# The last two routed experts in two halves of the sequences, the first two pairs of the linear attention inside the second half, one pair after another in the top-2 stage, wide router logits

## The chip, the cores and the metric

The kernel runs on one core of a Trainium2 chip. The metric is the device time of one execution in microseconds (us), from the first instruction to the last.

## The reference

Two layers work on x, 16 sequences of 256 tokens with 256 channels. What matters here is the end of the first layer and the start of the second.

```python
# layer 0, FFN: 16 experts, each takes the 32 best tokens of every sequence
h = gelu(x_tok @ Wg.T) * (x_tok @ Wu.T)          # 512 tokens in all, 512 hidden
flat = flat.at[flat_idx].add((h @ Wd.T) * topk_w)  # added into the token rows
# layer 1, attention over q = layernorm(x), K = context, causal and linear
scores = einsum('btd,bsd->bts', K, K) * tril
x = x + Q + einsum('bts,bsd->btd', scores, Q)
# layer 1, FFN: top 2 of 8 experts by token
logits = einsum('btd,de->bte', layernorm(x), Wg) + bg
top2_vals, top2_idx = top_k(logits, 2)
...
```

## The kernel before

Every engine runs its own program; the programs meet at semaphores. There are five stages, written one after another for each engine, with no barrier between them. Two stages matter.

Stage 2 is the loop over the 16 routed experts of layer 0. `pe_stage2` gives TensorE (PE) for expert x four steps f. A step has `up(x, f, 0)` and `up(x, f, 1)`, twelve matmuls of 512 moving columns (all 512 tokens), then `down(x - 1, f)` of the expert before, twelve matmuls of 256 columns for 128 tokens, and the transposes (`x_transposed`) of the next expert's tokens. ScalarE (ACT) does `gelu` and `h_high`, VectorE (DVE) `gate_up` and `h_low`: gelu, product, rounding, remainder, each on 128x512. `scaled` (ACT) writes `ye`, and `scatter` (GpSimd, called POOL) adds 128 token rows into `dACC` in memory. The 512 tokens lie by sequence, so that block `tt` holds sequences 4tt to 4tt+3.

Stage 3 treats the 16 sequences as 8 pairs (`PAIRS`); pair i is sequences 2i and 2i+1. It starts by waiting until all four chains of scatters (`sc_st`) have landed, since pair 0 lies in block 0 but the wait is for all. The steps for a pair are these, with the name of the code and of the tile that it writes.

- SyncE loads x (`x_in`) and the transposed context (`ctxT_in`).
- DVE: `x_stats`, `x_eps`; POOL: `rsqrt(of_x(i))`; DVE: `x_shift`; ACT: `query` (tile Q), `add_q`.
- PE: `own_scores(b)`; DVE: `mask_scores(b)` (tile S); PE: `attend(b)`; DVE: `add_attention(b)`.
- DVE: `z_stats`, `z_eps`; POOL: `rsqrt(of_z(i))`; DVE: `z_shift`; ACT: `z_normed` (tile z); PE: `z_transposed`; ACT: `z_copy` (tile zT); PE: `logits(i)`, which writes 8 columns for each 128 tokens.
- DVE: `add_bias(i)`, `pick(i)`, the last of which is the running count `before`; PE: `places(i)`, which turns counts into places in each expert's list; DVE: `slots(i)`, the last of which is `po`, the row numbers.
- POOL: `slots_out(i, c)` for c of 0 to 3, two indirect DMAs each, so eight of them a pair, which write the entries into the table `dSL`.

From pair 2 on, one `rsqrt` does z of pair i and x of pair i+2 together (128x8 in place of 128x4).

The order is software-pipelined by hand, in the loops `for i in STEPS`. In step i, DVE does `z_shift(i)` and then `add_bias(i - 1)`, `pick(i - 1)` and `slots(i - 1)`; PE does `places(i - 1)` before `z_transposed(i)`; POOL issues `slots_out(i - 2, ...)` around `rsqrt(of_z(i))`. Stage 4, the routed experts of layer 1, reads `dSL`, and it cannot begin before all 64 of these DMAs have landed (`sp.wait_ge(*sx_st.all())`).

Of the kernel before, what the change touches and what calls it, by code (L numbers as in the profile page):

```python
# [87 lines left out]
def build(nc, A, out):  # L88
    ctx = ExitStack()
    with ctx:  # L90
# [1087 lines left out]
        BPS = ((0,), (1,), (2, 3), ())  # L1178


        def pe_stage2(pe):
# [9 lines left out]
            def up(x, f, m):  # L1191
                bank = banks[2 * m + f % 2]
                was = bank.take(*((a_ex, "gelu", x, f) if m == 0 else (v_ex, "gf", x, f)))
                if was:
                    pe.wait_ge(*was)
                if f == 0:
                    pe.wait_ge(*v_ex.of("w", x, m))
                if f == 0 and m == 0:
                    pe.wait_ge(*v_ex.of("xl", x, 3))
# [6 lines left out]
                ins.then_inc(*pe_ex.up("up", x, f, m))  # L1206

            def down(x, tt):
# [3 lines left out]
                if tt == 0:  # L1212
                    pe.wait_ge(*v_ex.of("hl", x, 3))
# [11 lines left out]
            for x in range(E0 + 1):  # L1225
                for f in range(4):
                    if x < E0:
                        up(x, f, 0)
                        up(x, f, 1)
                    if x:  # L1230
                        down(x - 1, f)
                    if x + 1 < E0:
                        for bp in BPS[f]:
                            x_transposed(x + 1, bp)


        def dve_stage2(v):
# [11 lines left out]
            def gate_up(x, f):  # L1249
                v.wait_ge(*a_ex.of("gelu", x, f))  # L1250
                v.wait_ge(*pe_ex.of("up", x, f, 1))
                v.tensor_tensor(egf[f % 2][:, :], eg[f % 2][:, :], banks[2 + f % 2].t[:, :], ALU.mult).then_inc(*v_ex.up("gf", x, f))  # L1252

            def h_low(x, f):
                v.wait_ge(*a_ex.of("hh", x, f))
                v.tensor_tensor(ehl[x % 2][:, f, :], egf[f % 2][:, :], ehh[x % 2][:, f, :], ALU.subtract).then_inc(*v_ex.up("hl", x, f))
# [7 lines left out]
            for x in range(E0):  # L1264
                for f in range(4):
                    gate_up(x, f)
                    h_low(x, f)
                    if x + 1 < E0:
                        for bp in BPS[f]:
                            x_low(x + 1, bp)  # L1270
                        if f < 2:
                            w_low(x + 1, f)
                if x + 1 < E0:
                    w_low(x + 1, 2)
                if x == 3:
# [6 lines left out]
        def act_stage2(a):  # L1282
# [14 lines left out]
            def gelu(x, f):  # L1297
                a.wait_ge(*pe_ex.of("up", x, f, 0))
                if x or f >= 2:
                    a.wait_ge(*v_ex.of("gf", *((x, f - 2) if f >= 2 else (x - 1, f + 2))))  # L1300
                a.activation(eg[f % 2][:, :], banks[f % 2].t[:, :], ACT.Gelu).then_inc(*a_ex.up("gelu", x, f))

            def h_high(x, f):
                a.wait_ge(*v_ex.of("gf", x, f))
                if x >= 2 and f == 0:
                    a.wait_ge(*pe_ex.of("dn", x - 2, 3))
                a.copy(ehh[x % 2][:, f, :], egf[f % 2][:, :]).then_inc(*a_ex.up("hh", x, f))  # L1307
# [12 lines left out]
            for x in range(E0 + 1):  # L1320
                for f in range(4):
                    if x < E0:
                        gelu(x, f)
                        h_high(x, f)
                    if x:
                        scaled(x - 1, f)
                    if x + 1 < E0:
                        for bp in BPS[f]:
                            x_high(x + 1, bp)
                        if f < 2:  # L1330
                            w_high(x + 1, f)
                if x + 1 < E0:
                    w_high(x + 1, 2)


        def pool_stage2(g):
# [20 lines left out]
            for x in range(E0 + 1):  # L1357
# [64 lines left out]
        zer = M4.sb("zer", [128, 2, D])  # L1422
# [4 lines left out]
        S3 = M4.ring("S3", 6, [128, 3, 128])  # L1427
        sm3 = M4.ring("sm3", 2, [128, 2, 4, 16])
# [1056 lines left out]
```

## Time and profile before

| what | value |
|---|---|
| time, median of 3 runs | 1281.67 us (1280.89 to 1285.81) |
| time of the profiled execution | 1281.53 us |
| its span | 1279.8 us |
| PE busy | 1109.7 us, 87% |
| DVE busy | 906.5 us, 71% |
| ACT busy | 787.4 us, 62% |
| POOL busy | 647.7 us, 51% |
| mean granted TensorE clock | 0.93 of full |

The span is what the trace covers, from its first to its last instruction; the time has 1.7 us more around it. A share of busy time is a mean over stages that are limited by different things, so it tells little of one stage. Stage 2 is from about 380 to 658 us, stage 3 from 658 to 785, stage 4 begins at 795.

### The profile page before, as it was taken

The numbers are of one execution on the slowest core, as the hardware profiler recorded it, in microseconds if no ns is written. First come the engines' busy times: TensorE is split into PE (matmuls) and PEld (weight loads), VectorE is DVE, ScalarE is ACT, GpSimd is POOL, SyncE is SP. The second block draws the span as 40 slices with busy tenths as digits, with TensorE's granted clock in tenths as the row PEclk, the third lists the DMA queues.
The fourth block names the chain that finished last, engine by engine and source line by source line (L and its number), as shares of the span: only waits on it lengthen the run. The fifth ranks groups of instructions, "written<-read, shape, count | busy, mean of one in ns | idle before, by whom it ended". The sixth has DMA issues, their size and how long they took to land.

```text
span 1279.8 us, 23744 instructions
## 1 busy us (share of the span) xinstructions
PE 1109.7 (87%) x8184; PEld 1019.8 (80%) x8184; DVE 906.5 (71%) x1943; ACT 787.4 (62%) x1597; POOL 647.7 (51%) x583
## 2 busy tenths in 40 slices
PE   3689998898879999999979971999999999999950
PEld 2577787787758888888867861999999999999940
DVE  5787877777656666666637755787878778787857
ACT  3765656652336555665527641877878777787736
POOL 2544542343255555665343775346755655445336
PEclk8879999999989999999997775999999999999985
DMA  6553433320345687776656742668778776666639
GB/s 219 196 194 109 142 133 116 126 67 26 124 148 140 159 248 196 194 193 169 141 104 212 235 138 71 179 134 196 183 197 200 170 196 173 174 164 184 179 92 241
DMA packets 147495, 206.67 MB, mean 161 GB/s; under 512 B 29136, under 2 KB 121424, under 8 KB 140336
## 3 DMA queue, kind: packets, MB, share of 16 engines
q1 hardware_dynamic: 111376, 161.87, 38.4%
q0 software_dynamic: 35040, 42.75, 19.4%
q8 instruction: 65, 1.06, 0.3%
q10 hardware_dynamic: 960, 0.54, 0.1%
q14 instruction: 54, 0.44, 0.1%
HBM read 154.58 MB, written 50.53 MB: 160 GB/s over the span
## 4 chain that ended last, share of the span: by engine, by line
PE 70%; DVE 13%; POOL 5%; issue 5%; ACT 4%; DMA 2%; SPq 0%; ACTq 0%; DVEq 0%; POOLq 0%
PE pb L2051 15%; PE quad L2032 15%; PE quad L1203 13%; PE pb L1218 7%; PE quad L300 4%; PE pb L354 4%; PE pb L368 2%; DVE Dm L529 2%; POOL dSL L1885 2%; PE quad L2026 1%; PE quad L2004 1%; PE pb L1188 1%; PE quad L1483 1%; PE pb L265 1%; ACT Dm L841 1%
## 5 line engine op out<-in xcount | busy, mean ns | idle before, releaser
L2231 POOL DMA_INDIRECT dOUT<-y,es x71 | 122.2, 1721 | 189.9 <-DVE y L2133 170.0
L2051 PE MATMUL pb<-wh,hh 128*128 128x256 f32 x568 | 164.4, 289 | 1.1 <-DVE hl L2120 1.1
L2051 PE MATMUL pb<-wh,hl 128*128 128x256 f32 x568 | 160.7, 283 | 0.0
L2051 PE MATMUL pb<-wl,hh 128*128 128x256 f32 x568 | 160.7, 283 | 0.0
L1349 POOL DMA_INDIRECT dACC<-ye,idxJ x64 | 100.2, 1566 | 103.7 <-ACT ye L1313 54.7
L2120 DVE TENSOR_TENSOR hl<-gl,hh 128x512 fp32r<-128x512 f32 (+1 forms) x156 | 99.4, 642 | 56.4 <-ACT hh L2201 54.9
L2196 ACT ACTIVATE gl<-quad,b1c 128x256 f32<-128x256 f32 (+1 forms) x312 | 124.2, 449 | 24.0 <-PE quad L2026 14.4
L2051 PEld LDWEIGHTS pb<-wh,hh 128*128 128x128 f32 x568 | 108.9, 192 | 1.3 <-DVE hl L2120 1.3
L2051 PEld LDWEIGHTS pb<-wl,hh 128*128 128x128 f32 x568 | 109.0, 192 | 0.0
L2051 PEld LDWEIGHTS pb<-wh,hl 128*128 128x128 f32 x568 | 108.8, 192 | 0.0
L2032 PE MATMUL quad<-xh,wh 128*128 128x256 f32 x512 | 104.5, 286 | 3.4 <-DVE xl L2107 1.5
L2101 DVE TENSOR_TENSOR wl<-w2r,wh 128x1024 fp32r<-128x1024 f32 x78 | 95.6, 1226 | 14.2 <-ACT wh L2155 12.9
L2212 POOL DMA_INDIRECT xs<-dZ,es x71 | 89.4, 1259 | 28.5 <-issue 16.4
L2155 ACT CAST wh<-W 128x1024 fp32r x64 | 67.0, 1048 | 59.7 <-PE pb L2051 51.5
L2032 PE MATMUL quad<-xl,wh 128*128 128x256 f32 x512 | 103.7, 284 | 0.0
L2032 PE MATMUL quad<-xh,wl 128*128 128x256 f32 x512 | 103.6, 284 | 0.0
L1307 ACT CAST ehh<-egf 128x512 fp32r<-128x512 f32 x64 | 39.7, 620 | 100.0 <-DVE egf L1252 100.0
L2201 ACT CAST hh<-gl 128x512 fp32r<-128x512 f32 (+1 forms) x156 | 90.8, 582 | 5.0
L2101 DVE TENSOR_TENSOR wl<-W,wh 128x1024 fp32r<-128x1024 f32 x64 | 78.6, 1229 | 15.8 <-ACT y L2177 10.0
L1203 PE MATMUL quad<-xeh,ewh 128*128 128x512 f32 x256 | 84.5, 411 | 1.6 <-DVE xel L1246 1.6
L1341 POOL DMA_INDIRECT xe<-dH,idxJ x64 | 70.1, 1095 | 29.1 <-issue 18.6
L2032 PEld LDWEIGHTS quad<-xh,wh 128*128 128x128 f32 x512 | 80.4, 193 | 4.8 <-issue 1.9
(294 smaller groups left out, 3326.8 us busy)
## 6 DMA issues: line engine op xcount, KB each, us to landing
w2r<-in_W SPq DMA_DIRECT2D x39, 1024.0 KB, 6.0
MB<-dM SPq DMA_DIRECT2D x16, 1024.0 KB, 5.2
wraw<-in_Wg SPq DMA_DIRECT2D x16, 512.0 KB, 6.5
wraw<-in_Wu SPq DMA_DIRECT2D x16, 512.0 KB, 8.1
wraw<-in_Wd SPq DMA_DIRECT2D x16, 512.0 KB, 5.2
W<-in_W SPq DMA_DIRECT2D x8, 1024.0 KB, 10.7
w1p<-in_W SPq DMA_DIRECT2D x7, 1024.0 KB, 8.0
b2c<-in_b SPq DMA_DIRECT2D x39, 128.0 KB, 3.2
```

Source lines behind the costliest of these rows:

```text
L1203: ins = pe.matmul(bank.t[:, :], a_[m][x % 2][:, 512 * k + 128 * f:512 * k + 128 * f + 128], b_[x % 2][:, k, :], start=n == 0, stop=n == 5)
L1218: ins = pe.matmul(bank[:, 0:256], a_[x % 2][:, f, 128 * tt:128 * tt + 128], b_[2][x % 2][:, 256 * f:256 * f + 256], start=n == 0, stop=n = ...
L1341: g.indirect_dma_start(out=xe[x % 2][:, bg, :], out_offset=None, in_=dH[:, :], in_offset=bass.IndirectOffsetOnAxis(ap=idxJ[:, bg, x:x + 1] ...
L1349: g.indirect_dma_start(out=dACC[:, :], out_offset=bass.IndirectOffsetOnAxis(ap=idxJ[:, tt, x:x + 1], axis=0), in_=ye[x % 2][:, tt, :], in_ ...
L2032: ins = pe.matmul(bank[:, TS * c:TS * c + width(i)], ww[:, k, fs], xx[i % 2][:, k, 0:width(i)], start=m == 0, stop=m == 5)
L2051: ins = pe.matmul(bank.t[:, 0:256], a_[s][:, c, 128 * tt:128 * tt + 128], b_[n % 3][:, 256 * c:256 * c + 256], start=half == 0 and m == 0, ...
L2101: v.tensor_tensor(w_dst(wl[n % 3], kind), src, w_dst(wh[n % 3], kind), ALU.subtract).then_inc(*v_t.up("w", n))
L2120: v.tensor_tensor(hl[hidden(i, half)][:, 2 * q_:2 * q_ + 2, w], gl[(2 * (2 * i + half) + q_) % 3][:, :, w], hh[hidden(i, half)][:, 2 * q_: ...
L2196: ins = a.activation(g_[:, c, 0:width(i)], ab4.of(i, half, q_)[:, TS * c:TS * c + width(i)], ACT.Gelu, bias=b1c[i % 6][:, cc:cc + 1])
L2201: a.copy(hh[hidden(i, half)][:, 2 * q_:2 * q_ + 2, 0:width(i)], g_[:, :, 0:width(i)]).then_inc(*a_t.up("hh", i, half, q_))
L2212: g.indirect_dma_start(out=xs[i % 3][:, c, :], out_offset=None, in_=dZ[:, :], in_offset=bass.IndirectOffsetOnAxis(ap=es[i % 6][:, c, 1:2]. ...
L2231: g.indirect_dma_start(out=dOUT[:, :], out_offset=bass.IndirectOffsetOnAxis(ap=es[i % 6][:, tt, 1:2].bitcast(U32), axis=0), in_=y1[i % 2][ ...
```

## The change

Stage 2 now runs over units (`UNITS2`). The first fourteen are experts 0 to 13 as before. The last two experts are cut into halves of the sequences: expert 14 for blocks 0 and 1 (unit 14), expert 15 for blocks 0 and 1 (unit 15), expert 14 for blocks 2 and 3 (unit 16), expert 15 for blocks 2 and 3 (unit 17, `LAST`). A half unit has matmuls of 256 columns in `up`, and tiles of 128x256 on ACT and DVE; `down` is unchanged, with two blocks a unit, at f of 1 and 2.

SyncE now waits only for block 0 before it loads x of pairs 0 and 1, and for block 1 before pairs 2 and 3. Inside unit 17 the engines also do `own_scores(0)` and `(1)`, `x_stats(0)` and `(1)`, `mask_scores(0)` and `(1)`, `x_shift(0)` and `(1)`, `query(0)` and `(1)`. After its last `up`, PE does `attend(0)`, `attend(1)`, `own_scores(2)` and `(3)`, and then the two `down` of unit 17. The scatters of unit 16 and 17 stand between the first `rsqrt` on POOL.

In stage 3 the order is by pair. In step i, DVE does `pick(i)`, `slots(i)`, then `z_stats(i + 1)` and `z_shift(i + 1)`; PE does `logits(i)`, `own_scores` of the pair after next, `places(i)`; POOL does `slots_out(i - 1, 0)` and `(1)`, then `rsqrt(of_z(i))`, then `slots_out(i - 1, 2)` and `(3)`. The router weight is copied 16 times side by side (`w1w`), so that a matmul of `logits` has 128 moving columns in place of 8; `add_bias` reads the first 8 of each. The tiles of stage 3 lie elsewhere in memory, and the tables at its end have tiles of their own.

```diff
+        UNITS2 = [(x, (0, 1, 2, 3)) for x in range(E0 - 2)]
+        UNITS2 += [(x, bps) for bps in ((0, 1), (2, 3)) for x in (E0 - 2, E0 - 1)]
...
-                        ins = pe.matmul(bank.t[:, :], a_[m][x % 2][:, 512 * k + 128 * f:512 * k + 128 * f + 128],
-                                        b_[x % 2][:, k, :], start=n == 0, stop=n == 5)
+                        ins = pe.matmul(bank.t[:, wide(u)], a_[m][x % 2][:, 512 * k + 128 * f:512 * k + 128 * f + 128],
+                                        b_[x % 2][:, k, span(u)], start=n == 0, stop=n == 5)
...
+                    if u == LAST and f in (1, 2):
+                        own_scores(pe, f - 1)
+                    if u > LAST and f == 0:
+                        attend(pe, 0)
+                        attend(pe, 1)
+                        own_scores(pe, 2)
+                        own_scores(pe, 3)
...
+                    if x == LAST and f == 1:
+                        x_stats(v, 0)
+                        x_eps(v, 0)
+                    if x == LAST and f == 2:
+                        mask_scores(v, 0)
+                        x_shift(v, 0)
+                        x_stats(v, 1)
+                        x_eps(v, 1)
+                    if x == LAST and f == 3:
+                        mask_scores(v, 1)
+                        x_shift(v, 1)
...
+                    if u == LAST and f == 2:
+                        query(a, 0)
+                        query(a, 1)
...
-                        ins = pe.matmul(banks[6].t[:, 8 * c:8 * c + 8], zT[j % 2][:, k, 128 * c:128 * c + 128], w1r[:, k, :], start=k == 0, stop=k == 1)
+                        ins = pe.matmul(banks[6].t[:, 128 * c:128 * c + 128], zT[j % 2][:, k, 128 * c:128 * c + 128], w1w[:, k, :, :],
+                                        start=k == 0, stop=k == 1)
...
+            for i in range(1, PAIRS + 1):
+                slots_out(i - 1, 0)
+                slots_out(i - 1, 1)
                 if at(i) is not None:
                     rsqrt(of_z(i), "z", i)
-                if at(i - 2) is not None:
-                    slots_out(i - 2, 2)
-                    slots_out(i - 2, 3)
+                slots_out(i - 1, 2)
+                slots_out(i - 1, 3)
+                if i == 1:
+                    rsqrt(of_x(3), "x", 3)
...
-            for s in sc_st:
-                sp.wait_ge(*s.all())
+            sp.wait_ge(*sc_st[0].all())
             x_in(0)
             x_in(1)
+            sp.wait_ge(*pe_ex.of("up", LAST - 1, 3, 1))
+            ctxT_in(1)
+            sp.wait_ge(*sc_st[1].all())
+            x_in(2)
+            x_in(3)
```

The order on POOL, from its first `rsqrt` of stage 3 (`sm<-sm,mhalf`) on. A row `dSL` x4 is half a pair, x8 is the second half of one pair and the first half of the next. Before, all six `rsqrt` up to z of pair 1 come first, and `rsqrt` of z of pair 2 stands inside pair 0:

```order
L1875 TENSOR_TENSOR sm<-sm,mhalf 128x4 x6
L1885 DMA dSL<-en,po 35840x16 x4
L1875 TENSOR_TENSOR sm<-sm,mhalf 128x8
L1885 DMA dSL<-en,po 35840x16 x8
L1875 TENSOR_TENSOR sm<-sm,mhalf 128x8
L1885 DMA dSL<-en,po 35840x16 x8
```

Of the change, from the last scatters (`dACC`) on:

```order
L1938 TENSOR_TENSOR sm<-sm,mhalf 128x4
L1404 DMA dACC<-ye,idxJ 4096x256
L1966 MEMSET zer 128x512
L1948 DMA dSL<-en,po 35840x16 x4
L1938 TENSOR_TENSOR sm<-sm,mhalf 128x4
L1948 DMA dSL<-en,po 35840x16 x4
L1938 TENSOR_TENSOR sm<-sm,mhalf 128x4
L1948 DMA dSL<-en,po 35840x16 x4
L1938 TENSOR_TENSOR sm<-sm,mhalf 128x8
L1948 DMA dSL<-en,po 35840x16 x8
```

The second row `sm` there is z of pair 1 and now stands inside pair 0; the third is x of pair 3, and the 128x8 is z of pair 2, inside pair 1. So z of a pair moved from two pairs ahead of its own table entries to one.

The order on PE in the middle of stage 3. Before, the places (L1529, L1530) that stand here belong to the pair ahead of the one whose z is transposed (L1508) and whose logits (L1521) are made:

```order
L1497 MATMUL quad<-Q,S 128x256
L1529 MATMUL pb<-firsts,stri 128x32
L1530 MATMUL pb<-before,ones 128x32
L1508 MATMUL pb<-ident,z 128x128 x8
L1521 MATMUL pb<-w1r,zT 128x8 x8
L1483 MATMUL quad<-c3T 128x256 x2
L1485 MATMUL quad<-c3T 128x128 x2
L1483 MATMUL quad<-c3T 128x256 x2
L1485 MATMUL quad<-c3T 128x128 x2
```

Of the change, the same place:

```order
L1567 MATMUL quad<-Q,S3c 128x256
L1579 MATMUL pb<-ident,z 128x128 x8
L1592 MATMUL pb<-w1w,zT 128x128 x8
L1553 MATMUL quad<-c3T 128x256 x2
L1555 MATMUL quad<-c3T 128x128 x2
L1553 MATMUL quad<-c3T 128x256 x2
L1555 MATMUL quad<-c3T 128x128 x2
L1601 MATMUL pb<-firsts,stri 128x32
L1602 MATMUL pb<-before,ones 128x32
```

The places are now of the same pair as the logits above them, with two `own_scores` between.

## Rows read from the trace of the kernel before

**Rows 1.** The page, chain that ended last, shares by engine.

```profile
PE 70%; DVE 13%; POOL 5%; issue 5%; ACT 4%; DMA 2%; SPq 0%; ACTq 0%; DVEq 0%; POOLq 0%
```

**Rows 2.** The chain in order of time: start us, us, what.

```profile
617.16 2.75 PE quad L1203 x12
619.90 1.43 PE pb L1218 x12
...
652.30 5.99 PE pb L1218 x48
658.30 0.86 PE quad L1483 x4
659.16 0.45 PE quad L1485 x4
...
663.53 9.16 issue
```

**Rows 3.** Groups by form, DVE and ACT: busy us, mean ns, idle before.

```profile
L2120 DVE TENSOR_TENSOR hl<-gl,hh 128x256 fp32r<-128x256 f32 x28 | 11.8, 424 | 9.6 <-ACT hh L2201 9.5
L2196 ACT ACTIVATE gl<-quad,b1c 128x256 f32<-128x256 f32 x256 | 106.9, 468 | 9.6 <-PE quad L2032 9.2
```

**Rows 4.** Timelines of POOL and DVE at the stage's start: start us, us.

```profile
660.31 1.54 POOL L1349 DMA_INDIRECT dACC<-ye,idxJ  x1 [0.30 <-issue]
668.03 1.41 DVE L1573 BATCH_NORM_STATS2 sm<-x 128x6 f32<-128x256 f32 x4 [3.91 <-DMA x<-dACC]
```

**Rows 5.** Groups by form, POOL, 690 to 786 us.

```profile
L1885 POOL DMA_INDIRECT dSL<-en,po x64 | 62.1, 970 | 24.8 <-issue 17.6 <-DVE po L1676 6.8 <-DVE top L1751 0.3
L1875 POOL TENSOR_TENSOR sm<-sm,mhalf 128x8 f32<-128x8 f32 x4 | 6.7, 1673 | 0.7 <-DVE sm L1597 0.7
```

**Rows 6.** Timeline of POOL.

```profile
681.02 1.01 POOL L1875 TENSOR_TENSOR sm<-sm,mhalf 128x4 f32<-128x4 f32 x1 [2.33 <-DVE sm L1597]
...
694.23 1.06 POOL L1885 DMA_INDIRECT dSL<-en,po  x1 [5.72 <-DVE po L1676]
...
699.46 1.67 POOL L1875 TENSOR_TENSOR sm<-sm,mhalf 128x8 f32<-128x8 f32 x1 [0.38 <-DVE sm L1597]
...
711.67 1.67 POOL L1875 TENSOR_TENSOR sm<-sm,mhalf 128x8 f32<-128x8 f32 x1 [0.17 <-DVE sm L1597]
...
783.92 0.96 POOL L1885 DMA_INDIRECT dSL<-en,po  x1 [0.30 <-issue]
```

**Rows 7.** Timeline of ACT, pair 0.

```profile
682.26 2.08 ACT L1802 ACTIVATE z<-x,sm 128x256 f32<-128x256 f32 x4 [2.79 <-DVE sm L1604]
```

**Rows 8.** Timeline of PE, pair 0.

```profile
684.49 0.63 PE L1508 MATMUL pb<-ident,z 128*128 128x128 f32 x4 [0.36 <-ACT z L1802]
685.94 1.92 PE L1521 MATMUL pb<-w1r,zT 128*128 128x8 f32 x16 [0.82 <-ACT zT L1811]
...
692.22 0.39 PE L1530 MATMUL pb<-before,ones 128*128 128x32 f32 x2
```

**Rows 9.** Timeline of DVE, pair 0.

```profile
688.62 0.19 DVE L1627 TENSOR_TENSOR lg<-pb,bgr 128x32 f32<-128x32 f32 x1
...
690.44 0.24 DVE L1653 TENSOR_TENSOR_SCAN before<-carry,firsts 128x40 f32<-128x40 f32 x1
...
692.64 0.19 DVE L1665 SCALAR_TENSOR_TENSOR rt<-io8f,pb 128x32 f32<-128x32 f32 x1 [1.68 <-PE pb L1530]
...
693.12 0.22 DVE L1676 TENSOR_REDUCE po<-rt 128x8 uint32<-128x64 f32 x1
```

**Rows 10.** Windows: busy of PE, PEld, DVE, ACT, POOL; then PEclk, DMA, GB/s.

```profile
665.00:672.60 7.60, 0.00 (x0) 0.00 (x0) 3.55 (x20) 1.10 (x3) 1.05 (x1) 0.71 0.96 329
690.00:692.00 2.00, 2.00 (x8) 1.72 (x7) 0.86 (x5) 1.99 (x5) 0.00 (x0) 0.50 1.03 361
692.00:694.00 2.00, 2.00 (x13) 1.85 (x13) 1.36 (x7) 1.71 (x4) 0.00 (x0) 0.99 0.47 73
```

**Rows 11.** The chain in order of time, a later pair.

```profile
764.55 3.48 PE pb L1521 x16
```

More of the change, by code:

```diff
@@ L1263, in dve_stage2 @@
                 x_low(0, bp)
-            for x in range(E0):
+            for x in range(len(UNITS2)):
                 for f in range(4):
@@ L1319, in act_stage2, with expert_rows_out @@
                 x_high(0, bp)
-            for x in range(E0 + 1):
+            for u in range(len(UNITS2) + 1):
                 for f in range(4):
[L1322 to L1333, printed above, removed]
+                    if u < len(UNITS2):
+                        gelu(u, f)
+                        h_high(u, f)
+                    for x, tt in turn_down(u - 1, f):
+                        if u <= LAST:
+                            scaled(x, tt)
+                    if u == LAST and f == 2:
+                        query(a, 0)
+                        query(a, 1)
+                    for bp in turn(u + 1, f):
+                        x_high(UNITS2[u + 1][0], bp)
+                    if u + 1 < E0 and f < 2:
+                        w_high(u + 1, f)
+                if u + 1 < E0:
+                    w_high(u + 1, 2)
+            add_q(a, 0)
+            add_q(a, 1)
+            query(a, 2)
+            query(a, 3)
+            a.wait_ge(*r3_ld.all())
+            a.copy(w1w[:, :, :, :], w1r[:, :, :].unsqueeze(2).to_broadcast([128, 2, 16, E1])).then_inc(*a_l1.up("w1w"))
+            add_q(a, 2)
+            scaled(E0 - 1, 2)
+            z_normed(a, 0)
+            scaled(E0 - 1, 3)
+            z_normed(a, 1)
+        def expert_rows_out(g, x, tt):
+            g.wait_ge(*a_ex.of("y", x, tt))
+            if x:
+                g.wait_ge(*sc_st[tt].of(x - 1))
+            g.indirect_dma_start(out=dACC[:, :], out_offset=bass.IndirectOffsetOnAxis(ap=idxJ[:, tt, x:x + 1], axis=0),
+                                 in_=ye[x % 2][:, tt, :], in_offset=None, compute_op=ALU.add).then_inc(*sc_st[tt].up(x, by=16))
         def pool_stage2(g):
@@ L1356, in pool_stage2 @@
             gather(1)
-            for x in range(E0 + 1):
+            for x in range(LAST):
                 if x + 2 < E0:
@@ L1363, in pool_stage2 @@
                 if x:
-                    for tt in range(4):
-                        scatter(x - 1, tt)
+                    for tt in UNITS2[x - 1][1]:
+                        expert_rows_out(g, UNITS2[x - 1][0], tt)
         def expert_w_in(sp, x, m):
@@ new lines, in own_scores @@
+        def own_scores(pe, b):
+            if b < 4:
+                bank, was = tb_ex.take(("own", b), v_l1, "S", b)
+            else:
+                bank, was = sb3.take((b,), v_l1, "S", b)
+            if was:
+                pe.wait_ge(*was)
+            j, t0 = b // 2, 256 * (b % 2)
+            pe.wait_ge(*ct_ld[j % 2].of(j))
+            t = c3T[j % 2]
+            for k in range(2):
+                pe.matmul(bank[:, 0:256], t[:, k, t0:t0 + 128], t[:, k, t0:t0 + 256], start=k == 0, stop=k == 1)
+            for k in range(2):
+                ins = pe.matmul(bank[:, 256:384], t[:, k, t0 + 128:t0 + 256], t[:, k, t0 + 128:t0 + 256], start=k == 0, stop=k == 1)
+            ins.then_inc(*pe_l1.up("S", b))
@@ new lines, in attend @@
+        def attend(pe, b):
+            bank, was = qb3.take((b,), v_l1, "x3", b)
+            if was:
+                pe.wait_ge(*was)
+            pe.wait_ge(*a_l1.of("Q", b))
+            pe.wait_ge(*v_l1.of("S", b))
+            s, q_ = S3[b % 6], Q3[b // 2 % 2][:, chunks(b), :]
+            pe.matmul(bank[:, 0:256], s[:, 0, :], q_[:, 0, :], start=True, stop=True)
+            pe.matmul(bank[:, 256:512], s[:, 1, :], q_[:, 0, :], start=True, stop=False)
+            pe.matmul(bank[:, 256:512], s[:, 2, :], q_[:, 1, :], start=False, stop=True).then_inc(*pe_l1.up("Q", b))
@@ L1676, in slots @@
                 v.tensor_reduce(po[:, p, :, :].rearrange("p c k -> p k c"), oh[:, :, :, :], AX.X, ALU.max).then_inc(*v_r3.up(p, "po"))
-            for b in range(4):
-                mask_scores(b)
-            x_stats(0)
-            x_eps(0)
             v.memset(carry[:, :, 0:1], 0.0)
```

474 lines of the change are left out of this document (240 added, 234 removed).

## The prediction

> **What bounds the kernel now.** I read the page's chain first: over the whole run PE is 70% of what ends last [rows 1], so most of the time is matmuls one after another. Then the chain in order of time around the edit. Up to 652 us it is only PE, twelve matmuls of 512 columns in 2.75 us and twelve of 256 in 1.43 [rows 2]. So the edit in stage 2 is worth only what PE is given or spared. After `own_scores(3)` PE stands still for 9.16 us [rows 2]: it waits for x of pair 0, which was loaded only after the last scatter. That scatter was issued at 660.31 and DVE had its data at 668.03, 7.7 us later [rows 4].
>
> From there on the engine to read is POOL. Each indirect DMA into `dSL` takes 0.970 us and 0.30 us follow before the next; there are 64 of them, from 694.23 to 784.88 [rows 5, 6]. 64 times 1.27 is 81 us, the six `rsqrt` between them are 4 of 1.67 and 2 of 1.0, and that makes 90 of the 90.65 us. So POOL is full from the first entry of pair 0 to the end of the stage, with a period of 12.2 us a pair (699.46 to 711.67 [rows 6]), and stage 4 waits for its last DMA. Two numbers decide what the edit does: when that first `dSL` DMA starts, and whether POOL stays full after it.
>
> **The change part by part.**
>
> *Halves.* Twelve matmuls of 256 columns take 1.43 us, of 512 take 2.75 [rows 2]. Sixteen groups of 1.43 in place of eight of 2.75 are 22.9 against 22.0, so 0.9 us more. The tiles on ACT and DVE shrink to 0.47 and 0.42 us [rows 3]; two loops a group (gelu, product, rounding, remainder) stay near PE's 1.43, and the `down` groups give slack. I charge nothing beyond.
>
> *Start of unit 17.* Unit 14 starts at 617.2 less the transposes of two blocks that unit 13 no longer does (2 x 0.22, since four matmuls of 128 columns take 0.45 [rows 2]): 616.7. Units 14 to 16 have 12 `up` and 8 `down` groups, 20 x 1.43 = 28.6, and six blocks of transposes, 1.3. Unit 17 starts at 646.6.
>
> *Is x there?* Expert 15's block 0 leaves PE 4.3 us into unit 16 (637.6), its scatter is issued at about 642.5, and 7.7 us later, as now [rows 4], x is ready: 650.2. DVE comes to `x_stats(0)` after f = 1, at 646.6 + 4.3. It is there just in time.
>
> *From there to the first `dSL`.* PE does `up`, `up`, `down`, `own_scores` (0.86 + 0.45 = 1.31 [rows 2]), `up`: 7.0 us into the unit. Product, rounding and remainder of f = 2 are 1.5 with their hand-overs, mask and shift 0.9: 9.4. The two `query` take 2.1, the length of four such ACT instructions [rows 7]: 11.5. ACT is in order, so `gelu` of f = 3 is behind them: 12.0; its product, rounding, remainder 1.5, mask of pair 0's second sequence 0.6: 14.1. Then PE does without a pause `attend(1)` 1.3 (six passes of 256 columns), two `own_scores` 2.6, two `down` 2.9, `attend(2)` 1.3, transposes 0.5, `attend(3)` 1.3, transposes 0.5, logits 1.9 [rows 8], two `own_scores` 2.6, places 0.4: 29.4. Slots are 0.7 [rows 9], the hand-over 0.3. The first `dSL` DMA starts 30.4 us into unit 17, at 677.0, against 694.23: a gain of 17.2 us.
>
> *Wide logits.* Sixteen passes of 8 columns take 1.92 us at the full clock [rows 8]. Four passes of 128 columns in `own_scores` take 0.45 [rows 2], so sixteen take 1.8. Columns cost nothing here.
>
> *The new order.* Here I expect the loss. Now POOL does for each pair: four `dSL`, `rsqrt` of the next z, four `dSL`. Before, everything between the `rsqrt` of z of pair i and its `po` had twelve more microseconds of POOL work to hide behind. Now only the second four DMAs of pair i-1 cover it: 4 x 1.27 = 5.1 us. Call L the time from the end of `rsqrt(z i)` to the first `dSL` of pair i. POOL waits for L less 5.1 every pair, and what is queued behind that wait is the next `rsqrt`, thus the next pair.
>
> L at the full clock, from rows 7 to 9: hand-over and four ACT instructions 2.3, the second transposes end at 3.1, its copy and hand-overs 0.8, the second half of the logits 1.0: 4.9. Add_bias to `before` takes 2.06 (688.62 to 690.68), but PE has two `own_scores` first, 2.6: 7.5. Places 0.5, slots and hand-over 1.0: 9.0. In the trace the same chain with the same PE order exists once, for pair 0: 682.03 to 694.23, L = 12.2 [rows 6 to 9]. It has one `query` between the copies and the clock at half for a time. Those two are my bounds.
>
> Which is nearer depends on the clock. In the trace it falls in the 9.16 us pause (mean 0.71 over it), is at half, 0.50, in 690 to 692 although PE is busy there, and back at 0.99 in the next window [rows 10]. In the new order PE has, per pair, its work up to `places` at 8.0 and one `attend` to 9.3; the other waits for `z_stats` and a mask and runs from about 11.3 to 12.6; then nothing until the next z at about 17. That is one 1.3 us piece in 7.7. I expect the clock at half when z arrives: transposes 1.0 each, logits 3.5 [rows 11], and full again somewhere in `own_scores`. That gives 6.6 for the logits' end, 9.6 for `own_scores`, L = 11.0 for pairs 1 to 5, and 10.3 for pairs 6 and 7, which have no `own_scores`: the sum is 75.6.
>
> The Trainium skill (TensorE: Matmul & The Clock Gate, HAM oscillation) says that a loop whose pause between bursts is long enough starts every burst at half clock. By that rule the wide logits cannot hold the clock in this order and the sum is the one with 11.0; if they did hold it, it would be the one with 9.0, below. The pause of 9.16 us agrees; no row here has a pause of this loop's length.
>
> *Sum.* The end of the last `dSL` is the first start plus seven times (four DMAs 4.85, `rsqrt`, L) plus the last eight, 9.87. The seven `rsqrt` are 4 x 1.67 + 3 x 1.05 = 9.8. So 677.0 + 34.0 + 9.8 + 75.6 + 9.9 = 806.3, against 784.88: 21.4 us later. The tables on DVE after the last `po` stay under the last eight DMAs. Behind, stage 4 is unchanged. The profiled execution took 1281.53 us (span 1279.8 and 1.7 around it), 0.1 from the median, so I predict 1303 us.
>
> Break-even is where L sums to 54.2, thus 7.75 a pair. Even at the full clock and with `places` ahead of `own_scores` L is 8.5.
>
> **The rivals.**
>
> *A. The clock holds.* The wide logits keep PE at full clock. L is 9.0 for five pairs and 8.5 for two, 62 in all: the end is at 792.7, 7.8 us later, 1289 us. For it: the fall at 688 follows the 8-column logits. Against: the pauses.
>
> *B. Every chain is as long as pair 0's now, or the head is late.* L = 12.2 seven times is 85.4, the end 816, 31 later, 1313 us. If x lands after DVE asks for it, DVE holds `gate_up` of unit 17 and PE behind it; x has under 1 us to spare and a landing 4 us late costs 4.
>
> *C. Faster.* One mechanism: POOL stays full. Then the stage is 92 us from 677.0 and the kernel takes 1265. It needs L under 5.1 for that, and under 7.75 to win at all. For it: only that ACT and DVE hold less work between the steps than now. Against: L's ACT and DVE parts alone (3.9 + 2.06 + 1.0) are 7.0, and PE's matmuls are on top.
>
> *D. About no change.* L near 8, with a head 1 or 2 us earlier than I have it.
>
> **How the numbers follow.** My case, L of 10 to 12 and the head within 3 us, 1295 to 1310: 0.60. A: 0.13. B: 0.13. C: 0.06. D: 0.08. The time is that of my case, 1303. The range goes from 1287 (A, with the head 2 us early) to 1315 (B with 2 us more); C and most of D are left out. 0.5%, or 6.4 us, is about what a measurement of this kernel can tell from no change, so slower begins at 1288: slower 0.84, within it 0.09, faster 0.07.
>
> **What would show it.** The first `dSL` DMA at 677, give or take 3. Then POOL waiting 4 to 7 us for `po` before the first `dSL` of each pair, and a period of 16 to 18 us between `rsqrt` of 128x8 in place of 12.2. PE with a pause of about 4 us before each z, and the granted clock well under full in the transposes and logits. Unit 17 beginning near 646.6 with PE full up to its `attend`. I am wrong if POOL's DMAs of one pair follow those of the last without a wait, or if the last one ends before 785.

## The result, and the profile after

The changed kernel takes 1306.07 us (median of 4 runs, 1304.87 to 1306.97) against 1282.01 of before (median of 4). The ratio of the runs is 1.0167, 95% interval 1.0152 to 1.0183; the two medians give 1.0188, so the loss is 21 to 24 us. The prediction was 1303. The profiled execution takes 1304.87 us with a span of 1303.1, 23.3 longer than before's 1279.8.

I begin with the chain by engine on the page of after, which answers to [rows 1].

```profile
PE 70%; DVE 12%; POOL 6%; ACT 4%; issue 4%; DMA 3%; SPq 0%; ACTq 0%; DVEq 0%; POOLq 0%
```

It says little, since it is a mean over all stages and stage 3 is a tenth of the span. The form view of POOL from 678 to 806 us, the counterpart of [rows 5], says more (busy us, mean ns, then idle before and its releasers).

```profile
L1948 POOL DMA_INDIRECT dSL<-en,po x64 | 62.2, 972 | 59.0 <-DVE po L1742 36.7 <-issue 16.3 <-DVE cn L1807 6.0
L1938 POOL TENSOR_TENSOR sm<-sm,mhalf 128x8 f32<-128x8 f32 x4 | 6.7, 1674 | 0.1
```

The same DMAs take the same 0.97 us, but POOL now waits 43 us before them for `po` (36.7, and 6.0 put down to a neighbour of it on DVE); before it was 7. Both include the wait ahead of the first DMA (5.5 and 5.7), so between the DMAs it is 37 us against 1. The timeline of POOL, beside [rows 6], shows where:

```profile
678.80 1.01 POOL L1948 DMA_INDIRECT dSL<-en,po  x1 [5.50 <-DVE po L1742]
...
683.63 1.06 POOL L1938 TENSOR_TENSOR sm<-sm,mhalf 128x4 f32<-128x4 f32 x1
...
693.65 1.02 POOL L1948 DMA_INDIRECT dSL<-en,po  x1 [2.88 <-DVE po L1742]
...
698.50 1.67 POOL L1938 TENSOR_TENSOR sm<-sm,mhalf 128x8 f32<-128x8 f32 x1
...
710.75 0.95 POOL L1948 DMA_INDIRECT dSL<-en,po  x1 [5.57 <-DVE po L1742]
...
715.51 1.67 POOL L1938 TENSOR_TENSOR sm<-sm,mhalf 128x8 f32<-128x8 f32 x1
...
804.52 1.03 POOL L1948 DMA_INDIRECT dSL<-en,po  x1 [0.30 <-issue]
```

The first `dSL` DMA starts at 678.80 in place of 694.23, and the last is over at 805.55 in place of 784.88. Between the `rsqrt` of z lie 17.0 us (698.50 to 715.51) where there were 12.2. The chain in order of time goes through one of these waits; columns are start us, us, what.

```profile
698.50 1.68 POOL sm L1938
...
700.99 1.58 ACT z L1869 x3
702.57 0.14 issue
702.71 0.88 PE pb L1579 x4
703.58 3.17 PE pb L1592 x16
706.75 0.86 PE quad L1553 x4
707.62 0.45 PE quad L1555 x4
708.06 0.86 PE quad L1553 x4
708.93 0.45 PE quad L1555 x4
```

This is L, from the end of one `rsqrt` (700.17) to the first DMA of its pair (710.75), 10.6 us: normed z, transposes, logits, the two `own_scores` ahead of `places`, slots. It is the chain of the prediction, link for link. PE comes to it out of a pause, as its timeline and the windows over it show (columns as in [rows 10]).

```profile
701.72 0.63 PE L1579 MATMUL pb<-ident,z 128*128 128x128 f32 x4 [4.18 <-ACT z L1869]
```

```profile
697.50:701.70 4.20, 0.04 (x1) 0.01 (x1) 1.49 (x6) 1.21 (x3) 3.66 (x4) 1.00 0.03 9
701.70:705.00 3.30, 2.92 (x16) 2.73 (x17) 1.62 (x7) 2.71 (x6) 2.69 (x3) 0.69 0.51 156
705.00:706.50 1.50, 1.50 (x10) 1.50 (x9) 0.00 (x0) 1.18 (x3) 0.19 (x1) 0.55 1.02 292
706.50:709.60 3.10, 3.10 (x24) 2.89 (x22) 2.54 (x20) 1.43 (x4) 0.00 (x0) 1.00 1.02 315
```

PE stands still for 4.18 us with the clock still granted in full. It falls to the lower of its two levels, 1.2 GHz, after PE has resumed, in the middle of the logits, and is back at 2.4 at 706.5.

What surrounds the stage also moved. This execution comes to stage 2 at 372.0, before's at 369.3, with the same code ahead of it; from the last `dSL` DMA to the end of the span it takes 497.5, before's 494.9. Over the 13 profiled executions of this study these two vary from 369.3 to 374.5 and from 494.3 to 498.2, and two executions of one code (e4 and e11) differ in them by 2.4 and 3.6. So 18.0 of the 23.3 us are in stages 2 and 3, and the other 5.3 are no more than what executions differ by. I read every experiment from its own trace, by two stretches and their sum: **head** is from the first matmul of stage 2 to the first `dSL` DMA (in the five kernels that are after's up to there it varies from 304.7 to 308.5, so a difference of heads under 4 us says little by itself), **slots** from there to the end of the last one, which is the reproducible number. A line of the matmuls in each of the two kernels gives its first start, which is the start of stage 2, and its last:

```profile
L1230 PE MATMUL quad<-xeh,ewh x288: 282/390/760, 372.0 to 658.9; 128*128 128x512 f32 x112, 128*128 128x256 f32 x32
```

```profile
L1203 PE MATMUL quad<-xeh,ewh x256: 389/395/775, 369.3 to 648.7; 128*128 128x512 f32 x128
```

| kernel | head | slots | sum | time, us | over its own before, us | ratio to before (95%) |
|---|---|---|---|---|---|---|
| before | 324.9 | 90.6 | 415.6 | 1282.0 to 1285.5 | 0 | 1 |
| after | 306.8 | 126.8 | 433.5 | 1306.07 | 24.1 | 1.0167 (1.0152 to 1.0183) |
| e1_rsqrt_early | 307.0 | 105.9 | 412.8 | 1284.38 | 0.0 | 0.9995 (0.9982 to 1.0009) |
| e2_narrow_logits | 304.2 | 141.9 | 446.2 | 1316.06 | 31.6 | 1.0262 (1.0212 to 1.0312) |
| e3_wide_before | 322.8 | 90.4 | 413.1 | 1283.04 | -2.5 | 0.9980 (0.9964 to 0.9995) |
| e4_pipelined | 308.6 | 94.1 | 402.8 | 1272.68 | -11.7 | 0.9900 (0.9874 to 0.9927) |
| e5_filled | 308.5 | 123.2 | 431.7 | 1300.63 | 16.2 | 1.0128 (1.0097 to 1.0159) |
| e6_pipelined_narrow | 310.4 | 96.1 | 406.5 | 1271.84 | -12.9 | 0.9891 (0.9873 to 0.9909) |
| e7_pipelined_2 | 308.5 | 94.2 | 402.7 | 1272.25 | -13.3 | 0.9888 (0.9867 to 0.9909) |
| e8_halves_only | 314.1 | 96.1 | 410.2 | 1279.74 | -5.8 | 0.9958 (0.9941 to 0.9975) |
| e9_filled_from_2 | 304.7 | 117.8 | 422.6 | 1298.83 | 13.3 | 1.0108 (1.0083 to 1.0133) |
| e10_early_and_filled | 306.1 | 104.4 | 410.5 | 1283.33 | -1.4 | 0.9990 (0.9979 to 1.0001) |
| e11_pipelined_again | 308.5 | 94.0 | 402.6 | 1272.42 | -12.3 | 0.9904 (0.9888 to 0.9921) |

The kernel before was measured anew with each group of experiments, on other chips, and took 1282.0 (with after), 1284.4 (e1, e2, e4, e5), 1285.5 (e3, e7, e8, e9) and 1284.7 (e6, e10, e11). A time of one group is therefore compared with a time of another by what each takes over its own before, here as a difference of medians.

### The profile page after: what moved, and what is told of

Same layout as the page of the kernel before. It is cut to its first block, busy times and chain, and to the rows that moved or that the text cites. A ratio compares the mean times of both kernels' runs of the same rounds, so it can differ in the third digit from the quotient of the medians.

```text
span 1303.1 us, 23989 instructions
## 1 busy us (share of the span) xinstructions
PE 1117.0 (86%) x8280; PEld 1028.6 (79%) x8280; DVE 907.6 (70%) x1959; ACT 790.1 (61%) x1614; POOL 641.6 (49%) x583
## 4 chain that ended last, share of the span: by engine, by line
PE 70%; DVE 12%; POOL 6%; ACT 4%; issue 4%; DMA 3%; SPq 0%; ACTq 0%; DVEq 0%; POOLq 0%
PE pb L2130 15%; PE quad L2111 14%; PE quad L1230 12%; PE pb L1245 7%; PE pb L354 4%; PE quad L300 4%; POOL dSL L1948 3%; PE pb L368 2%; PE pb L1592 2%; PE quad L2105 2%; DVE Dm L529 2%; PE quad L2083 1%; PE pb L265 1%; PE pb L1214 1%; ACT Dm L841 1%
## 5 line engine op out<-in xcount | busy, mean ns | idle before, releaser
L2310 POOL DMA_INDIRECT dOUT<-y,es x71 | 116.4, 1639 | 198.8 <-DVE y L2212 183.5
L1357 ACT CAST ehh<-egf 128x512 fp32r<-128x512 f32 (+1 forms) x72 | 41.2, 573 | 100.9 <-DVE egf L1285 100.9
L1948 POOL DMA_INDIRECT dSL<-en,po x64 | 62.2, 972 | 59.0 <-DVE po L1742 36.7
L1230 PE MATMUL quad<-xeh,ewh 128*128 128x512 f32 (+1 forms) x288 | 87.7, 386 | 1.5 <-DVE xel L1279 1.5
## 6 DMA issues: line engine op xcount, KB each, us to landing
W<-in_W SPq DMA_DIRECT2D x8, 1024.0 KB, 11.4
```

The costliest lines, as they stand in the source:

```text
L1230: ins = pe.matmul(bank.t[:, wide(u)], a_[m][x % 2][:, 512 * k + 128 * f:512 * k + 128 * f + 128], b_[x % 2][:, k, span(u)], start=n == 0, ...
L1948: g.indirect_dma_start(out=dSL[:, :], out_offset=bass.IndirectOffsetOnAxis(ap=po[:, p, c, k:k + 1], axis=0), in_=en[:, p, c, k, :], in_off ...
L2310: g.indirect_dma_start(out=dOUT[:, :], out_offset=bass.IndirectOffsetOnAxis(ap=es[i % 6][:, tt, 1:2].bitcast(U32), axis=0), in_=y1[i % 2][ ...
```

## The experiments

**How much cover the `rsqrt` leaves (e1).** The changed kernel, with the `rsqrt` of the next z after two DMAs of a pair instead of four.

```diff
                 slots_out(i - 1, 0)
-                slots_out(i - 1, 1)
                 if at(i) is not None:
                     rsqrt(of_z(i), "z", i)
+                slots_out(i - 1, 1)
```

> The changed kernel with one line moved on POOL: the rsqrt of z of pair i follows the first dSL DMA of pair i-1 and its three... that is, it stands after one of the two halves' first entries (slots_out 0) instead of after two (slots_out 0 and 1), so after 2 DMAs, with 6 behind it. Theory (POOL's wait is L, from the end of the rsqrt to the next po, less the DMAs that cover it; what is queued behind it is the next rsqrt): the period becomes 2 DMAs (2.3 us) + rsqrt 1.7 + L 10.6 = 14.6 in place of 17.1, seven times 2.5 is 17.5 us less, about 1289 us. Rival: the period is set elsewhere (by ACT or DVE in their own order, or by the clock, which would find the same pause of PE); then it stays at 17.1 and the time at 1306.

Measured: 1284.38 us, the same as before; slots 20.9 shorter than after's, where 17.5 were expected. The rival, that ACT or DVE set the period, is out. The excess of 3.3 is in L, which now adds up to 70.2 over the seven pairs in place of 73.4: three chains at the full clock give 4.8, and pair 1's takes 1.4 of it back. POOL's timeline:

```profile
705.71 0.96 POOL L1948 DMA_INDIRECT dSL<-en,po  x1 [1.48 <-DVE po L1742]
...
707.96 1.67 POOL L1938 TENSOR_TENSOR sm<-sm,mhalf 128x8 f32<-128x8 f32 x1
...
720.36 0.96 POOL L1948 DMA_INDIRECT dSL<-en,po  x1 [3.20 <-DVE po L1742]
```

L of pair 2 is 9.0 (the `rsqrt` before is over at 696.69), of pair 3 it is 10.7. The windows tell them apart: the clock is 1.00 over pair 2's chain and 0.69 in pair 3's.

```profile
697.00:710.00 13.00, 9.06 (x57) 7.60 (x56) 8.76 (x48) 7.28 (x15) 9.47 (x10) 1.00 0.78 246
...
714.00:718.00 4.00, 4.00 (x21) 3.78 (x21) 1.71 (x17) 1.92 (x5) 2.55 (x3) 0.69 1.01 276
```

Of the seven chains three now run at 9.0 to 9.3 (pairs 2, 5, 6) and three at 10.6 to 11.0. Pair 1's 10.4 has another reason, which the chain shows: DVE waits there for `rsqrt` of x of pair 3, which stands on POOL behind all eight DMAs of pair 0 and is over at 690.91. DVE's order sets a limit to moving the `rsqrt` further up: it takes the statistics of the next z right after the slots of this pair, so that `rsqrt` has its input about 2 us after `po`.

**What the wide logits do (e2, e3, e6).** In the changed kernel, in the kernel before, and in the pipelined one below, the logits' width is exchanged (in the kernel before together with the copy on ACT that the wide ones need). In the changed kernel:

```diff
-  ins = pe.matmul(banks[6].t[:, 128 * c:128 * c + 128], zT[...], w1w[:, k, :, :],
+  ins = pe.matmul(banks[6].t[:, 128 * c:128 * c + 8], zT[...], w1w[:, k, 0, :],
```

> The changed kernel with the logits 8 columns wide again (the other copies of the router's weights are left out of the matmuls, nothing else changes). Theory: 128 columns cost nothing against 8, but at half clock they bring the clock back 3 us after PE resumes; with 8 columns the clock stays at half through own_scores, which takes 2.6 us at the full clock. Then L grows by up to 2.6 us in five pairs: 13 us more, 1314 to 1320. Rival: the width has no effect on the clock, 1306; a second rival, the columns cost time: faster than 1306.

Measured 1316.06, inside the theory's 1314 to 1320, though over its own before it is 31.6 us, only 7.5 more than after. The trace is clearer: slots are 15.2 longer than after's. The waits before pairs 2 to 4 are 8.65 to 8.91 in place of 5.6, that of pair 1 is 3.3 longer and that of pair 5 1.7, and the windows over pair 2's chain show why:

```profile
705.00:710.00 5.00, 5.00 (x23) 4.73 (x22) 1.24 (x15) 2.56 (x5) 1.58 (x2) 0.50 0.97 282
710.00:714.00 4.00, 4.00 (x16) 3.55 (x14) 1.44 (x8) 2.17 (x5) 0.00 (x0) 0.50 0.88 308
714.00:716.00 2.00, 1.90 (x11) 1.40 (x9) 1.44 (x8) 0.00 (x0) 0.46 (x1) 0.95 0.44 128
```

The clock is at 0.50 through logits and `own_scores`, although PE is busy all of the time. With 128 columns it is back by the end of the logits, 4.8 us after PE resumed and 3.1 after the logits began; the 3 us of the expectation is the second of these.

> The kernel before with only the wide logits (the copy of the router's weights made by ACT at the head of stage 3, sixteen passes of 128 columns in place of 8). Theory: no column cost, and in that order PE's clock is not what the pairs wait for: within 0.3% of before, at most 1 or 2 us faster for pair 0. Rival: the wide logits are worth as much there as in the changed kernel (3 us a pair): 20 us faster. Second rival: the copy on ACT holds the head of stage 3 up, 1 us slower.

Measured 0.998 of before: the theory's value, with the slots unchanged. The chain of pair 0, from the end of its `rsqrt` of z to its first `dSL` DMA, takes 11.1 us in place of 12.2, which is the gain expected for pair 0.

> The pipelined kernel (halves, prepared pairs, order of before) with logits of 8 columns in place of 128. Theory: where POOL is full, what the wide logits do for PE's clock is hidden behind it except for the pairs at the head, so within 2 us of the pipelined kernel, 1272 to 1275. Rival: they are worth what they were worth in the changed order, 12 us: 1284.

Measured 1271.84 against 1272.4 to 1272.7 with wide logits: no difference that the times can tell, although slots are 2 longer (96.1 against 94.1). The rival's 12 us are excluded. One and the same edit is worth 15.2 us of slots in one order and 2.0 in the other, where POOL's full queue covers the chain.

**Is it the pause? (e5, e9, e10)** The changed kernel with added matmuls that nobody reads, where PE stands still:

```diff
+                pe.wait_ge(*v_l1.of("l", i - 1))
+                for n in range(8):
+                    pe.matmul(banks[6].t[:, 256:512], ident[:, :], w1w[:, :, :, :], start=True, stop=True)
                 z_transposed(2 * i)
```

> The changed kernel with work added: eight matmuls of 256 columns, 0.44 us each at the full clock (3.5 us), into an unused half of the logits' bank, between the second attend of a pair and the transposes of z, where PE stands still for 4.2 us; their result is read by nobody. Theory (the pause costs the clock, and the clock costs L 1.6 us in each pair but the first): L falls from 10.6 to 9.0, the granted clock is 1.0 in 700 to 740, seven pairs give 10 us, 1296. Rival (the clock falls anyway, or PE's clock is not on L's path): 1306 or a little more.

Measured 1300.63, between theory and rival. The first two waits of POOL's timeline give the larger part of the reason:

```profile
696.62 1.03 POOL L1951 DMA_INDIRECT dSL<-en,po  x1 [6.08 <-DVE po L1745]
...
712.16 0.95 POOL L1951 DMA_INDIRECT dSL<-en,po  x1 [4.01 <-DVE po L1745]
```

Pair 2 has L = 9.0 as the theory has it, but before pair 1 PE has no pause, and there the filling itself held the chain up: 6.08 of wait in place of 2.88. In pairs 4 and 5 L is 9.8: the eight matmuls ran in part at the lower level there, took 4.3 and 5.1 us, and z waited behind them. Pair 7, which has no `attend` ahead of it, stays at 11.0. Hence the next:

```diff
-                for n in range(8):
+                for n in range(8 if i > 1 else 0):
```

> The kernel with the filled pause, but the eight added matmuls only from pair 2 on, since before pair 1 PE has no pause, and there they put its first dSL DMA 3.0 us off. Theory (the clock alone explains the rest of L): 3 us less than with all of them, 1297 to 1298, L of 9.0 to 9.1 where PE never pauses for longer. Rival: the clock falls for pair 2 instead, and 1300 to 1301 stays.

Measured 1298.83 (1294.32 to 1300.76), a little over the theory's 1297 to 1298; over its own before it is 13.3 us against 16.2 with all the filling, which is the theory's 3 us. The trace is clearer than the time: slots of 117.8, which is 8.9 less than after's. PE's timeline and two windows:

```profile
695.70 3.62 PE L1618 MATMUL pb<-w1w,ident 128*128 128x256 f32 x16
700.04 0.63 PE L1579 MATMUL pb<-ident,z 128*128 128x128 f32 x4 [0.72 <-ACT z L1872]
701.02 0.63 PE L1579 MATMUL pb<-ident,z 128*128 128x128 f32 x4 [0.35 <-ACT z L1872]
701.49 2.02 PE L1592 MATMUL pb<-w1w,zT 128*128 128x128 f32 x16
```

```profile
701.50:705.00 3.50, 3.50 (x28) 3.37 (x27) 1.54 (x16) 2.63 (x6) 1.70 (x2) 1.00 0.94 275
705.00:708.00 3.00, 2.88 (x18) 2.30 (x16) 2.61 (x14) 2.11 (x5) 0.49 (x1) 1.00 1.04 318
```

The clock does not fall here, the logits take 2.02 in place of 3.38, and L is 9.0 to 9.1 for pairs 2 to 5 and 8.9 for pair 6. Pair 7 stays at 10.4: PE pauses for 4.81 us behind its filling, and its logits take 2.92. More work on PE made the kernel shorter than the changed one. But still 1.0108 of before: the clock is a quarter of the loss in slots (8.9 of 36.1 us), not its main cause.

Then both repairs together, e1's place of the `rsqrt` and a filling as long as the shorter pause that e1 leaves:

```diff
-                for n in range(8 if i > 1 else 0):
+                for n in range(3 if i > 1 else 0):
```

> The changed kernel with both repairs: the rsqrt of z after two dSL DMAs in place of four, and three added matmuls of 256 columns (1.3 us; nobody reads them) before the transposes of z from pair 2 on, as long as PE's pause there of 1.2 to 1.6 us. Theory: L is 9.0 for each pair, POOL's period 2 DMAs 2.3, rsqrt 1.7 and L 9.0, 13.0 us; against the kernel with the early rsqrt alone, where two pairs had 10.7 and the last 11.0, 4 to 5 us less: 1279 to 1281; DVE, which takes the statistics of the next z only after the slots of this pair, allows no more. Rival: the clock has nothing left to give, 1284.

Measured 1283.33, nearer to the rival's 1284 than to 1279 to 1281. Over its own before it is 1.4 us less than e1, and slots are 1.5 shorter than e1's. The trace has L at 9.0 to 9.1 in pairs 2 to 5, as the theory says, but the other three take back most of it. Pair 1 is at 11.4: its two `attend` ran at the lower level (0.50 in 680.5 to 685.8) after a pause of 3.27 us, while e1 in the same place, after the same pause of 3.27, had 1.00; why the one fell and the other did not is open. In pair 6, at 10.6, the filling itself was in the way:

```profile
750.46 2.04 PE L1618 MATMUL pb<-w1w,ident 128*128 128x256 f32 x6
752.34 1.04 PE L1579 MATMUL pb<-ident,z 128*128 128x128 f32 x8
```

It stood behind an `attend` at the lower level, took 2.0 us in place of 1.5 and let the transposes begin 3.4 us after the `rsqrt`, against 1.5 in after. Pair 7, at 10.4, has no `attend` ahead of it; three matmuls leave a pause of 3.1 us, and its logits take 3.11.

**Without the new order (e4, e11, e7).** The halves, the prepared pairs and the wide logits stay; from pair 1 on PE, DVE, ACT and POOL have the order of before. POOL and PE:

```diff
+            rsqrt(of_z(1), "z", 1)
+            slots_out(0, 0)
+            rsqrt(of_x(3), "x", 3)
+            slots_out(0, 1)
-            for i in range(1, PAIRS + 1):
-                slots_out(i - 1, 0)
-                slots_out(i - 1, 1)
+            for i in range(2, PAIRS + 2):
+                if i > 2:
+                    slots_out(i - 2, 0)
+                    slots_out(i - 2, 1)
                 if at(i) is not None:
                     rsqrt(of_z(i), "z", i)
...
+                if i > 1:
+                    places(i - 1)
                 if at(i) is not None:
                     z_transposed(2 * i)
                     z_transposed(2 * i + 1)
                     logits(i)
-                if at(i + 2) is not None:
-                    own_scores(pe, 2 * i + 4)
-                    own_scores(pe, 2 * i + 5)
-                places(i)
+                if at(i + 3) is not None:
+                    own_scores(pe, 2 * i + 6)
+                    own_scores(pe, 2 * i + 7)
```

> The changed kernel's halves, prepared pairs and wide logits, but from pair 1 on in the order of the kernel before: own_scores three pairs ahead, places one pair later, rsqrt of z one pair ahead of its logits on POOL and before the slots of the pair before it. Theory (the halves and the prepared pairs do what they were reckoned at, and the whole loss is the new order's): first dSL DMA at 679 to 680, POOL full from there with a period of 12.2 to 12.6 us, last dSL DMA over at 771 to 776, 1269 to 1275 us. Rival (the halves and the prepared pairs cost something of their own, or POOL can't be kept full without the start that it had): 1282 or more.

Measured 1272.68, inside the theory's range. Its profiled execution was the slowest of the four, 1276.84, and came to stage 2 at 374.5, so that the first `dSL` DMA was at 683.11 and the last one over at 777.25, both later than expected. And again:

> The pipelined kernel once more, the same code, for a narrower interval: 0.988 to 0.992 of before, 1270 to 1274 us. It would be wrong if it came within 0.5% of before.

1272.42, 0.9904, with the first `dSL` DMA at 680.60 and the last one over at 774.63. The form view of POOL in e4, 683 to 778 us, beside after's above:

```profile
L1952 POOL DMA_INDIRECT dSL<-en,po x64 | 62.8, 981 | 22.3 <-issue 18.1 <-DVE po L1746 3.9 <-DVE table L1826 0.3
L1942 POOL TENSOR_TENSOR sm<-sm,mhalf 128x8 f32<-128x8 f32 x4 | 6.7, 1677 | 3.0 <-DVE sm L1673 3.0
```

One wait of 3.9 for the first `po`, one of 3.0 for the statistics of pair 2, and after that only the hand-overs. The difference between after and e4 is all in slots, 126.8 against 94.1; the head of e4 is 1.8 longer. e4 moves steps on four engines at once. e1, which moves one step on POOL alone, takes 20.9 of these 32.6 us; no run divides the remaining 11.7 between the orders of PE, DVE and ACT.

Then two moves at its head (e7): on POOL the `rsqrt` of z of pair 2 comes one `slots_out` later; on PE, and on DVE in the same way, places and slots of pair 0 come ahead of one `own_scores` and one mask.

```diff
+                else:
+                    slots_out(0, 2)
                 if at(i) is not None:
                     rsqrt(of_z(i), "z", i)
-                slots_out(i - 2, 2)
+                if i > 2:
+                    slots_out(i - 2, 2)
                 slots_out(i - 2, 3)
```

```diff
             own_scores(pe, 4)
-            own_scores(pe, 5)
             places(0)
+            own_scores(pe, 5)
```

> The pipelined kernel of the run before (halves, prepared pairs, order of before) with two lines moved: on POOL the rsqrt of z of pair 2 one slots_out later, since POOL stood there for 3 us; on PE and DVE places and slots of pair 0 ahead of one own_scores and one mask. Theory: POOL is what ends last, so each idle microsecond taken from it comes back: 2.5 and 0.6, thus 3 us less than 1272.7, 1269 to 1270. Rival: what POOL waits for moves on to the next pair: 1272 to 1273.

Measured 1272.25: the rival's case. The wait of 3.0 shrank to 0.85, but 2.32 came back before pair 1's first DMA, and slots stayed at 94.2. A later `rsqrt` made the next pair's chain late by as much. The second move gave nothing that the head shows (308.5 in e7 and e11).

And the halves alone (e8), against e4; on DVE, ACT and POOL the pairs' steps move in the same way:

```diff
-                    if u == LAST and f in (1, 2):
-                        own_scores(pe, f - 1)
-                    if u > LAST and f == 0:
-                        attend(pe, 0)
-                        attend(pe, 1)
-                        own_scores(pe, 2)
-                        own_scores(pe, 3)
+            for b in range(4):
+                own_scores(pe, b)
+            attend(pe, 0)
+            attend(pe, 1)
```

> The pipelined kernel with the two halves, but nothing of the pairs done within them: own_scores, attend, x statistics and query of pairs 0 and 1 follow the last unit. It tells apart what the halves give (x of pair 0 no longer lands late) from what the preparation gives. Theory: the 9.2 us pause of PE goes, the first dSL DMA comes at 684 to 688 in place of 694, and the time is 1275 to 1279, so that the halves hold more of the gain than the preparation. Rival: without the preparation the chain after the last unit is as long as in the kernel before, 1282, and the preparation is everything.

Measured 1279.74, 0.9958 (0.9941 to 0.9975), a little above the theory's 1275 to 1279, with the first `dSL` DMA at 687.49. By heads, the halves take 8.6 us off (e3 322.8, e8 314.1) and the preparation 5.5 more (e4 308.6). But a head is not yet a gain. In e8 POOL stands for 5 us inside pair 0, waiting for the statistics of pair 2:

```profile
698.44 1.68 POOL L1935 TENSOR_TENSOR sm<-sm,mhalf 128x8 f32<-128x8 f32 x1 [5.04 <-DVE sm L1658]
```

So slots are 5.7 longer than in e3, and of the sums (e3 413.1, e8 410.2, e7 402.7) the halves hold 2.9 and the preparation 7.5. The times of these three, all from one group, say the same: 3.3 and 7.5 us. The theory had the halves hold more of the gain; they hold less.

## Why the prediction was right

*The head.* Predicted: first `dSL` DMA at 677.0, 17.2 us earlier. Measured 678.80; reckoned from the start of stage 2, which was 2.7 later in this execution, it is 18.1 earlier, of which up to 4 can be what heads differ by. Unit 17 began at 648.3 (predicted 646.6), which is 1.0 earlier from the start of stage 2 than predicted. From there to the first `dSL` DMA it took 30.5, predicted 30.4. Of its parts the landing was mis-sized: from the issue of the scatter at 644.47 to DVE's read it took 9.1 us, not 7.7. These chain rows, which answer to [rows 4], show both pieces:

```profile
644.47 3.75 DMA dACC<-ye,idxJ
648.24 5.32 DMA x<-dACC
653.59 1.42 DVE sm L1638 x4
```

DVE stood for 0.84 us for it, so x was not quite "just in time". Halves and preparation bring the first DMA forward as reckoned, but even with POOL full behind them (e4, e11) they are worth 12 us of time and not the 17.2 of the head: in e4 the head is 16.3 shorter than before's and slots are 3.5 longer.

*L and the wait that takes the place of POOL's cover.* Predicted 11.0 for pairs 1 to 5 and 10.3 for 6 and 7, 75.6 in all. Measured 8.96, 10.58, 10.65, 10.64, 10.64, 10.93 and 11.0, thus 73.4. Pair 1's was 2.0 shorter: PE had been at its `attend` since 680.46 and paused for 0.24 us at most before the transposes at 686.16, and the clock was back in full by then. So POOL waited 2.9 us there, less than the 4 to 7 that were to show the case, and 5.6 to 6.0 in the six others. In pairs 2 to 5 `own_scores` ran wholly at the full clock, 0.4 less than I gave; pairs 6 and 7 were 0.6 and 0.7 longer, with 0.50 to 0.52 granted over all of their transposes and logits. The end of the logits was predicted 6.6 us into L and came at 6.6 (706.75 less 700.17). That L less the DMAs behind the `rsqrt` is what POOL waits for is shown by e1: two DMAs more of cover, 20.9 us less, and by e4, where the cover is a whole pair.

*The clock.* Predicted: a pause of about 4 us before each z and a clock well under full in transposes and logits. Before pair 2 the pause was 4.18; before pairs 3 to 5 it was two of 2.0 and 2.8 with an `attend` between them, before pair 6 two of 1.9 and 2.3, and before pair 7 one of 8.4. The logits of pairs 2 to 7 took 3.35 to 3.74 us, as predicted. The rule of the Trainium skill (TensorE: Matmul & The Clock Gate, HAM oscillation) is that a loop whose pauses are long enough starts each burst at half clock. The trace agrees with it in pairs 6 and 7, whose eight transposes take 2.07 us, and not quite in pairs 2 to 5: there the first four still took 0.63, and the clock fell behind them. e9 shows the pause to be the cause in pairs 2 to 6: filled, the clock stays, and L is 8.9 to 9.1, the figure of rival A. Rival A's premise, that the wide logits hold the clock, is false; they bring it back sooner, and what that is worth the prediction did not ask. Without them (e2) slots would have been 15.2 longer.

*Wide logits at no cost in columns.* 2.00 us for sixteen at the full clock in after (PE, 672.20) against 1.92 [rows 8], and e3 shows no loss.

*The sum.* The last DMA was over at 805.55, predicted 806.3. That the two are within 1 us is in part luck. From the start of stage 2 it came at 433.5, predicted 437.0: 3.5 sooner, 0.9 of it in the head, 2.2 in L and the rest in rounding. The start of stage 2 was 2.7 later, and the stretch behind the last DMA was 2.6 longer; neither was in the prediction, and both are inside what they vary by from one execution to the next. Together they make the 1.9 us that the profiled execution lies above 1303; the median is 1.2 above that. The mechanism, POOL waiting for L less its cover in each pair, was right, with sizes good to 2 us in L and 1 in the head.

*Rivals B, C, D.* None of them came true. Of B, x did come late, by 0.84 us, and no chain was as long as 12.2. C, POOL staying full, needed L under 5.1 and got 10.6; but e4 shows that POOL can be kept nearly full from the early start, with the other order.

## What to carry to other kernels

An engine that ends last and works through pairs needs its next input's chain hidden behind its queue. Before moving a step in program order, measure the chain from what releases it to what it feeds, and compare it with the work queued between the two: here 10.6 us against 5.1, and in pairs 2 to 5 the engine waited for the difference, 5.6. An early start and a denser loop are two changes; judge them apart. Here the one gave 13 us and the other took 31 (415.6, 402.8 and 433.5 in the sums; 12 and 36 by the medians), and the first alone, with the old order, is the fastest kind of kernel in this study: e4, e6, e7 and e11 can't be told apart by their times. And an earlier start of the engine that ends last is a gain only as far as its queue stays full behind it: in e8 8.6 us of head gave about 3 us of time.

## What was not expected of the hardware

- With 8-column logits and `own_scores` keeping PE busy for the whole of 705 to 714 us, 0.50 was granted all along (e2); with logits of 128 columns the clock was back 4.8 us after PE resumed (after, 701.7 to 706.5).
- The clock did not fall in PE's pause of 4.18 us but behind it: 1.00 was granted in 697.5 to 701.7, 0.69 in the 3.3 us that follow. This is not so for every pause. In the same trace it fell inside one of 3.28 us, and the `attend` that followed ran at half from its first matmul; in e1 the same code with a pause of 3.27 in that place kept 1.00.

```profile
677.30:680.40 3.10, 0.00 (x0) 0.00 (x0) 3.03 (x16) 2.53 (x6) 1.29 (x2) 0.78 1.02 310
680.40:685.80 5.40, 5.34 (x12) 3.87 (x12) 1.46 (x6) 0.87 (x2) 4.57 (x5) 0.50 0.92 312
```

- The code ahead of stage 2, the same in all kernels, varied by 5.2 us over 13 profiled executions, and the stretch behind the last `dSL` DMA by 4.0, while POOL's slots stretch was 94.1 and 94.0 in two executions of one kernel. A stretch between two events of one engine is the better ruler for a few microseconds.
